# First attention of a two-layer AdaLN kernel: row sums' reciprocals spread through DRAM, value products in one block

**Profile.** One profiled execution on the slowest core, in us unless ns is written; L12 is line 12 of the kernel. 1 busy time (PEld: TensorE's weight loads), 2 busy tenths in 40 slices (PEclk: granted clock), 3 DMA queues, 4 the chain that ended last, 5 costly groups with the idle time before them and its releaser, 6 DMA issues. The chain is left out here.

```text
span 3713.6 us, 76513 instructions
## 1 busy us (share of the span) xinstructions
PE 3164.8 (85%) x23839; PEld 2511.1 (68%) x23840; DVE 2612.8 (70%) x7259; ACT 2022.7 (54%) x4933; POOL 1414.4 (38%) x1776
## 2 busy tenths in 40 slices
PE   5999999999999963999981688888888889548998
PEld 3777777677777753699970477777777777547777
DVE  4898888989888856733336678877877877552444
ACT  3666666666666622155540567667666667213443
POOL 1111111111111111277761566666666667214430
PEclk9999999999999965999995899999999989657999
DMA  3000000000000002011113000000000000011111
GB/s 84 1 1 0 0 0 0 0 0 0 0 0 0 1 12 93 14 47 47 46 53 89 1 2 2 1 2 2 1 2 2 1 2 2 29 69 32 39 38 29
DMA packets 75265, 69.39 MB, mean 19 GB/s; under 512 B 17681, under 2 KB 66961, under 8 KB 74401
## 3 DMA queue, kind: packets, MB, share of 16 engines
q1 hardware_dynamic: 53744, 35.79, 3.3%
q0 software_dynamic: 12832, 26.31, 2.6%
q10 hardware_dynamic: 8448, 4.20, 0.4%
HBM read 44.76 MB, written 21.50 MB: 18 GB/s over the span
## 5 line engine op out<-in xcount | busy, mean ns | idle before, releaser
L529 ACT ACTIVATE PN<-duo,nmax 128x512 f32<-128x512 f32 (+3 forms) x1024 | 526.5, 526 | 370.7 <-DVE nmax L415 366.5
L1574 DVE TENSOR_SCALAR PT<-duo 128x384 int32<-128x384 int32 (+1 forms) x768 | 413.5, 593 | 224.8 <-PE duo L1763 217.9
L498 POOL TENSOR_TENSOR RB<-rec,one 128x256 f32<-128x256 f32 x256 | 156.7, 612 | 1089.3 <-DVE rec L423 1089.3
L415 DVE CUSTOM_DVE_ANT_0 duo<-duo,maskW 128x512 f32<-128x512 f32 (+3 forms) x1024 | 470.2, 520 | 32.9 <-PE duo L594 32.7
L1651 ACT ACTIVATE PT<-PT 128x384 f32<-128x384 f32 (+1 forms) x768 | 374.3, 558 | 152.3 <-DVE PT L1574 152.3
L593 PE MATMUL duo<-KH,QS 128*128 128x256 f32 (+2 forms) x1024 | 372.1, 374 | 5.1 <-ACT PN L529 1.7
L614 PE MATMUL duo<-ident,PN 128*128 128x128 f32 x2560 | 360.7, 279 | 12.8 <-DVE PT L436 11.6
L614 PEld LDWEIGHTS duo<-ident,PN 128*128 128x128 f32 x2560 | 277.9, 141 | 92.5 <-DVE PT L436 55.6
L627 PE MATMUL duo<-PT,V 128*64 128x512 f32 (+3 forms) x2048 | 332.0, 445 | 0.2
L436 DVE COPY PT<-duo 128x512 f32<-128x512 f32 x384 | 261.1, 680 | 88.5 <-PE duo L614 83.2
L1472 POOL TENSOR_TENSOR PT<-PT,Dg 128x256 f32<-128x256 f32 x256 | 196.5, 768 | 326.9 <-ACT PT L1651 322.1
(11 more groups left out here) (375 smaller groups left out, 7942.5 us busy)
## 6 DMA issues: line engine op xcount, KB each, us to landing
rows<-hn_h SPq DMA_DIRECT2D x32, 256.0 KB, 2.3
W<-in_w SPq DMA_DIRECT2D x3, 1792.0 KB, 13.0
X<-in_x SPq DMA_DIRECT2D x16, 256.0 KB, 5.5
yg<-ffn SPq DMA_DIRECT2D x16, 256.0 KB, 3.7
yg<-ffn ACTq DMA_DIRECT2D x16, 256.0 KB, 4.1
Y<-in_w SPq DMA_DIRECT2D x2, 2048.0 KB, 10.0
out<-X SPq DMA_DIRECT2D x16, 256.0 KB, 2.3
hg<-rows,idx POOLq DMA_INDIRECT x136, 2.6
```

What stands on the lines that cost most here:

```text
L415: ins = nc.vector.tensor_tensor_reduce(out=tile, in0=tile, in1=maskW[:, (NT - 1 - i) * P:S], scale=-1.0, scalar=-MASKED, op0=ALU.add, op1= ...
L529: ins = act.activation(PN[:, h % 4, pc:pc + (i + 1) * P], bank[(3 * h + k) % SRING][:, c:c + (i + 1) * P], ACT.Exp, bias=nmax[:, h % 2, i: ...
L1574: nc.vector.tensor_scalar(PT[:, h % PRING, c:c + w].bitcast(I32), bank[(3 * h + k) % SRING][:, m:m + w].bitcast(I32), 0x7FFFFFFF, None, AL ...
```

**Starting point.**

| | before |
|---|---|
| time, median of 3 runs (lowest to highest) | 3712.04 us (3710.33 to 3717.79) |
| profiled execution, its own time | 3715.29 us |
| its span | 3713.6 us |
| TensorE matmul busy | 3164.8 us (85%) |
| VectorE busy | 2612.8 us (70%) |
| ScalarE busy | 2022.7 us (54%) |
| GpSimd busy | 1414.4 us (38%) |

**Computes.**

```python
# h: 16 x 512 x 128, K, V: 1 x 512 x 128 (shared by the sequences)
q = jnp.einsum('bsd,hde->bhse', h, WQ)
k = jnp.einsum('btd,hde->bhte', K, WK)
v = jnp.einsum('btd,hde->bhte', V, WV)
scores = jnp.where(causal, jnp.einsum('bhse,bhte->bhst', q, k) * 64 ** -0.5, -jnp.inf)
wei = jax.nn.softmax(scores, axis=-1)
out = jnp.einsum('bhst,bhte->bhse', wei, v)
x = x + ga * (out.transpose(0, 2, 1, 3).reshape(b, s_q, -1) @ WO)
```

**Patch.** Reciprocals are taken once per pair instead of once per head. SyncE writes those of a pair to a DRAM buffer in the order of the rows (1024 values of four bytes), waits for the write, and reads each head's 512 back, spread over 64 partitions, into RS. RB, unit R, its transposes, its copy and GpSimd's broadcast are gone. All eight value products of a pair stand in the odd step; before, four stood in the even step. ScalarE copies unit 1 before it writes the next pair's queries; before, after them. With five units in place of six, the two transpose banks now alternate across pairs.

```diff
-            RB = sb(mem, "RB", [P, 2, NT, P])
+            recd = nc.dram_tensor("recd0", (2, 2, S), F32, kind="Internal").ap()
...
-            NU, NA, ND = R + 1, len(ON_ACT), R + 1 - len(ON_ACT)
-            EVEN_D, ODD_D, EVEN_A, ODD_A = ((R, 0), (2, "q", 4), ("q", 1), (3,))
+            NU, NA, ND = R, len(ON_ACT), R - len(ON_ACT)
+            EVEN_D, ODD_D, EVEN_A, ODD_A = ((0,), (2, "q", 4), (1, "q"), (3,))
...
-                return bank[TBANK + u % TRING]
+                return bank[TBANK + (p * NU + u) % TRING]
...
+                @block.sync
+                def _(sp):
+                    def spread(b, p, first):
+                        slot = p % 2
+                        sp.wait_ge(s_rc, b * NP0 + p + 1)
+                        if not (first and p < 2):
+                            sp.wait_ge(s_oc, b * NP0 + p - 1)
+                        sp.dma_start(recd[slot].rearrange("h (i p) -> p h i", p=P), rec[:, 2 * slot:2 * slot + 2, :],
+                                     allow_slow_non_contiguous=True)\
+                            .then_inc(s_rw, 16)
+                        sp.wait_ge(s_rw, 16 * (b * NP0 + p + 1))
+                        for hh in range(2):
+                            sp.dma_start(RS[64 * hh:64 * hh + 64, slot, :], recd[slot, hh:hh + 1, :].broadcast_to([HD0, S]))\
+                                .then_inc(s_rs, 16)
+
+                    for b in range(B):
+                        for p in range(NP0):
+                            spread(b, p, b == 0)
+                    sp.wait_ge(s_rs, 32 * B * NP0)
...
-                    def divide(b, h):
-                        dve.wait_ge(s_e, (b * H0 + h + 1) * 3)
-                        nc.vector.reciprocal(rec[:, h % 4, :], rsum[:, h % 4, :]).then_inc(s_rc, 1)
+                    def divide(b, p, first):
+                        dve.wait_ge(s_e, (b * H0 + 2 * p + 2) * 3)
+                        if not (first and p < 2):
+                            dve.wait_ge(s_rw, 16 * (b * NP0 + p - 1))
+                        c = slice(2 * (p % 2), 2 * (p % 2) + 2)
+                        nc.vector.reciprocal(rec[:, c, :], rsum[:, c, :]).then_inc(s_rc, 1)
...
-                        unit_taken(dve, b, p, R)
+                        dve.wait_ge(s_rs, 32 * (b * NP0 + p + 1))
...
-                        if h <= H0 and not (first and h == 0):
-                            divide(b, h - 1)
+                        if not odd and h <= H0 and not (first and h == 0):
+                            divide(b, p - 1, first)
...
-                            wide = rec[:, h % 4, :].unsqueeze(2).broadcast_to([P, NT, HD0])
-                            pool.tensor_tensor(RB[:, (h // 2) % 2, :, hh * HD0:(hh + 1) * HD0], wide, one[:, :].unsqueeze(2).broadcast_to([P, NT, HD0]),
-                                               ALU.mult).then_inc(s_rb, 1)
...
-                            if u == R:
-                                for i in range(NT):
-                                    last = nc.tensor.transpose(unit_bank(p, u)[:, i * P:(i + 1) * P], RB[:, p % 2, i, :], ident[:, :])
-                                last.then_inc(s_t, 1)
-                                continue
...
-                    def values(b, p, half, first):
-
-                        if half == 0:
-                            if not (first and p == 0):
-                                pe.wait_ge(s_oc, b * NP0 + p)
-                            for u in (2, 4):
-                                unit_taken(pe, b, p, u)
-                        for j, c in (KEYS[0], KEYS[2]) if half == 0 else (KEYS[1], KEYS[3]):
+                    def values(b, p, first):
+
+                        if not (first and p == 0):
+                            pe.wait_ge(s_oc, b * NP0 + p)
+                        for u in (3, 4):
+                            unit_taken(pe, b, p, u)
+                        for j, c in (KEYS[0], KEYS[2], KEYS[1], KEYS[3]):
...
-                        if half:
-                            last.then_inc(s_o, 1)
+                        last.then_inc(s_o, 1)
...
                             if due(p - 2, first):
-                                values(b, p - 2, 1, first)
+                                values(b, p - 2, first)
...
-                            if due(p - 2, first):
-                                transposes(b, p - 2, (R,), first)
-                                values(b, p - 2, 0, first)
```

More of the change, by code:

```diff
@@ L328, in adaln_two_layers @@
             ON_ACT = (1, 3)
-            NU, NA, ND = R + 1, len(ON_ACT), R + 1 - len(ON_ACT)
-            EVEN_D, ODD_D, EVEN_A, ODD_A = ((R, 0), (2, "q", 4), ("q", 1), (3,))
-            (s_mask, s_blank, s_chain, s_var, s_rstd, s_norm, s_xt, s_h, s_hh, s_hl, s_qp, s_qh, s_ql, s_s, s_mx, s_e, s_rc, s_rb, s_t, s_ta, s_td, s_o,
+            NU, NA, ND = R, len(ON_ACT), R - len(ON_ACT)
+            EVEN_D, ODD_D, EVEN_A, ODD_A = ((0,), (2, "q", 4), (1, "q"), (3,))
+            (s_mask, s_blank, s_chain, s_var, s_rstd, s_norm, s_xt, s_h, s_hh, s_hl, s_qp, s_qh, s_ql, s_s, s_mx, s_e, s_rc, s_rw, s_rs, s_t, s_ta, s_td, s_o,
              s_oc, s_y, s_at, s_ax, s_x, s_gate) = (sem(f"a0_{n}") for n in (
-                 "mask", "blank", "chain", "var", "rstd", "norm", "xt", "h", "hh", "hl", "qp", "qh", "ql", "s", "mx", "e", "rc", "rb", "t", "ta", "td",
+                 "mask", "blank", "chain", "var", "rstd", "norm", "xt", "h", "hh", "hl", "qp", "qh", "ql", "s", "mx", "e", "rc", "rw", "rs", "t", "ta", "td",
                  "o", "oc", "y", "at", "ax", "x", "gate"))
@@ L349, in unit_target @@
             def unit_target(p, u):
-                if u == R:
-                    return RS[:, p % 2, :]
                 if u == 4:
@@ L433, in take @@
                         dve.wait_ge(s_t, (b * NP0 + p) * NU + u + 1)
-                        if u != R:
-                            buffer_free(dve, b, p, first)
+                        buffer_free(dve, b, p, first)
                         nc.vector.tensor_copy(unit_target(p, u), unit_source(p, u)).then_inc(s_td, 1)
@@ L466, in step @@
                                     queries_low(nxt, 0)
-                            elif due(p - (2 if u == R else 1), first):
-                                take(b, p - (2 if u == R else 1), u, first)
+                            elif due(p - 1, first):
+                                take(b, p - 1, u, first)
                         if nxt is not None:
@@ L536, in take @@
                         act.wait_ge(s_t, (b * NP0 + p) * NU + u + 1)
[L537 to L541, removed]
+                        buffer_free(act, b, p, first)
                         act.activation(unit_target(p, u), unit_source(p, u), ACT.Copy).then_inc(s_ta, 1)
@@ L599, in transposes @@
                         for u in us:
[L600 to L603, removed]
+                            pe.wait_ge(s_e, (b * H0 + 2 * p + (1 if u < 2 else 2)) * 3)
                             n = p * NU + u - TRING
```

**Outcome.** The edit cost 4.7% of the run time.

The kernel takes 3887.74 us (median of 4 runs, 3887.13 to 3889.38) against 3712.68 us before: a ratio of 1.047, 95% interval 1.0452 to 1.0488. It is 175 us slower; 73 us faster had been forecast.

The account below looks back on a forecast made before the run. The prediction took TensorE to bound the first attention; 0.52 + 0.2 - 0.15 = 0.57 us a pair over 128 pairs, 73 us, gave 3712 - 73 = 3639 us, 8 times in 10 between 3605 and 3690.

Parts of the forecast that it names:

- What bounds the stage: First attention: TensorE sets the pace, busy 99% from 300 to 600 us, one pair of heads every 9.52 us.
- the sum on TensorE: Per pair of heads in the first attention: 0.52 + 0.2 - 0.15 = 0.57 us saved, 73 us in all.
- The three terms of that sum: Per pair: RB transposes and wait gone, 0.52 us; issue gap and unit 4 wait, 0.2; new odd-score stall, minus 0.15.
- one reason given: Unit 4's transposes no longer wait 0.38 us for unit 2's copy; part of the 0.2 us counted per pair.
- so I expect them hidden: New DRAM transfers of each pair's reciprocals cost nothing, being ready some 14 us before their product is weighed.
- strongest other side: Scattered write takes 12.2 us, SyncE's loop sets the pair at 12.2 us, kernel 4055 us; slower at all: chance 0.11.
- A chance of 0.11: Chance given to the changed kernel being slower; faster by over 0.2% had 0.85, within 0.2% had 0.04.

**Why the prediction was wrong.**

**What bounds the stage, and the sum on TensorE: right in the main, and a little low.** TensorE was taken to set the pace, and the change to free 0.57 us a pair, 73 us in all, if the transfers stayed hidden. With the reciprocals stored in contiguous pieces, and everything else as changed, the kernel takes 3623.7 us, 91 us below the kernel before, run beside it at 3714.9 us; a pair falls from 9.85 to 9.10 us (99 products between 303.3 and 1195.3 us). That is 0.71 us a pair (91 / 128) where 0.57 had been added up. The three terms of that sum were not measured apart, and one reason given did not come true: the weight loads of the pair's last transposes, expected to lose a wait of 0.38 us, still stand idle 0.38 us there (16.9 us in 44 gaps from 600 to 1000 us).

**The failed step: "so I expect them hidden".** The step took the new store and reads as hidden behind TensorE, and argued it from latency alone: the reciprocal is ready some 14 us before its product is weighed. That slack was read about right (15.2 us with the contiguous store, 715.90 to 731.06). But in the change SyncE issues store, wait and reads one after the other, once per pair, so what counts is the length of this round against TensorE's pair. The scattered store of four-byte pieces keeps SyncE waiting 9.3 us, issuing takes 1.6 us more, and the round of 10.9 us is longer than the 9.1 us that TensorE would need; the changed kernel takes 11.1 us a pair. This is the main cause of the loss: when only that store was changed from 1024 pieces of four bytes to 128 of 32 bytes, its wait fell from 9.3 us to 1.1 us (106.6 us over 99 stores) and the kernel from 3887.7 to 3623.7 us, 264 us. That kernel leaves out the order of the rows. No kernel that puts every 1/sum in its place and stores it fast was run, so the gain of 91 us is the worth of a hidden transfer, not yet a result.

**The landing was not priced.** No row of the kernel before had a store of four-byte pieces, and the prediction put in none. It named the loss as its strongest other side and priced it with a 16 KB load of 12.2 us, as a pair of 12.2 us and a kernel of 4055 us. The mechanism came true in a smaller size: 9.3 us of waiting and 1.6 us of issuing, which that price had left out, for a pair of 11.1 us and a kernel of 3887.7 us. A chance of 0.11 was too little for a term with no row behind it that could exceed the whole gain.

**The order of the work is not the cause.** The new order of value products and copies, with the reciprocals still spread by TensorE's transposes, took 3743.9 us, 29 us more than the kernel before beside it, through a wait of TensorE for the copy of RS that the changed kernel does not have. With the contiguous store that same order runs at 3623.7 us.

**What the store's slowness is, as far as shown.** Neither its bytes (4 KB) nor its 1024 pieces: with the pieces 16 or 64 bytes apart, in kernels whose reads leave most of them out, SyncE waited 2.8 and 2.3 us per store, and the kernel took 3620.8 and 3624.0 us. With the pieces side by side in eight blocks 8 KB apart it waited 26.9 us, and the kernel took 6138.1 us. Nor is it the reads in front of the store: the first store of the stage, with none in front of it, released its reads only 8.3 us after its issue. The Trainium skill, DMA: Bandwidth & Descriptors, section Specifications, says that below 512 bytes a transfer does read-modify-write. These pieces are all far below that, and the waits from 2.3 to 26.9 us show that here their place, and not their size alone, sets the landing. No run here shows the read-modify-write itself, and why touching pieces land late stays open.

**What to carry to other kernels.**

A transfer beside the critical path has two prices: its latency, against the slack of its consumer, and the length of the issuing engine's round, against the period of the loop. Ask for both, and measure a store of a kind that no row shows before counting it as hidden. Where values must be scattered in small pieces to DRAM, try starting the pieces 16 bytes apart, as here; what it costs to read them back from such places was not measured. Do not issue reads that something waits for right behind a slow store: a loop that did so took 4089.3 us instead of 3887.7. Whether another queue would spare them was not tried.

**What was not expected of the hardware.**

- A store can be done on the DMA engines and land much later: in the changed kernel the last packet was recorded by about 711.5 us, and the wait for the store ended at 717.58.
- A store of 1024 four-byte pieces kept SyncE waiting 2.3 us (64 bytes apart), 2.8 us (16 bytes apart), 9.3 us (side by side in 4 KB) and 26.9 us (side by side in eight blocks 8 KB apart).
- Reads issued right after such a store were held with it: with each pair's reads put behind the next pair's store, the data had moved by about 706 us and was released by 713.80. Overlapping the round so made the kernel slower, 4089.3 us.
- TensorE's granted clock averaged 0.93 from 300 to 600 us in the changed kernel, where the engine was busy 87% of the time and waited for ScalarE in nearly every pair (82 times from 300 to 1200 us), and 1.00 before, where it was busy 99%. 1.00 is the level of 2.4 GHz; 0.93 is a mean over that and the level of 1.2 GHz.
